# Field sums of an outer product read from PSUM, and outer weights summed in eight pieces

**Profile.** One profiled execution on the slowest core, in us unless ns is written; L12 is line 12 of the kernel. 1 busy time (PEld: TensorE's weight loads), 2 busy tenths in 40 slices (PEclk: granted clock), 3 DMA queues, 4 the chain that ended last, 5 costly groups with the idle time before them and its releaser, 6 DMA issues.

```text
span 707.2 us, 11244 instructions
## 1 busy us (share of the span) xinstructions
PE 542.5 (77%) x4192; PEld 495.0 (70%) x4192; DVE 299.5 (42%) x794; ACT 322.9 (46%) x834; POOL 515.3 (73%) x531
## 2 busy tenths in 40 slices
PE   0335978787877877887887886977889688877887
PEld 0225868687776867777686875867778687877886
DVE  1355535433433543444454433544435254534340
ACT  0450645525444553545545444553536356444440
POOL 5778777777777777777777777777777777777700
PEclk9999979789899988979799898998879798998998
DMA  8614141141514114141321414123151412314130
GB/s 312 212 32 78 25 85 33 31 85 27 89 26 87 28 30 85 26 91 23 63 52 30 84 27 92 24 56 59 26 89 26 91 22 55 62 26 89 28 72 0
DMA packets 55058, 43.83 MB, mean 62 GB/s; under 512 B 9699, under 2 KB 46323, under 8 KB 54515
## 3 DMA queue, kind: packets, MB, share of 16 engines
q1 hardware_dynamic: 38660, 26.84, 17.8%
q0 software_dynamic: 16384, 16.81, 11.5%
HBM read 42.56 MB, written 1.06 MB: 62 GB/s over the span
## 4 chain that ended last, share of the span: by engine, by line
POOL 73%; issue 22%; PE 3%; DMA 1%; ACT 1%; POOLq 0%; DVE 0%; SPq 0%; DVEq 0%
POOL emb L189 72%; PE ps_l L263 1%; PE ps_l L245 1%; PE ps_l L254 1%; POOL pool_gate_out L198 0%; ACT linT L472 0%; DMA emb<-tables,row_no 0%; DMA base_sb<-field_base 0%; PE ps_mlp L275 0%; PE ps_mlp L282 0%; POOLq L53 0%; PE ps_mlp L288 0%; POOLq L208 0%; PE ps_mlp L272 0%; PE ps_t L222 0%
## 5 line engine op out<-in xcount | busy, mean ns | idle before, releaser
L189 POOL DMA_INDIRECT emb<-tables,row_no x512 | 512.2, 1000 | 157.2 <-issue 153.6
L472 ACT COPY linT<-embT 64x256 f32<-64x256 f32 x256 | 162.9, 636 | 302.4 <-DVE embT L390 300.1
L390 DVE COPY embT<-ps_t 128x512 f32<-128x512 f32 x64 | 44.3, 692 | 292.8 <-PE ps_t L222 292.8
L245 PE MATMUL ps_l<-linT,wz_sb 128*128 128x128 f32 x1024 | 158.6, 328 | 11.5 <-DVE wpo_sb L446 11.4
L245 PEld LDWEIGHTS ps_l<-linT,wz_sb 128*128 128x128 f32 x1024 | 153.8, 242 | 17.5 <-issue 17.5
L342 ACT COPY gram<-ps_g 32x64 f32<-32x64 f32 x512 | 136.9, 267 | 54.0 <-PE ps_g L234 47.8
L342 DVE COPY gram<-ps_g 32x64 f32<-32x64 f32 x512 | 135.8, 265 | 41.1 <-PE ps_g L234 35.0
L222 PE MATMUL ps_t<-id_sb,emb 128*128 128x128 f32 x256 | 49.8, 326 | 127.6 <-DMA emb<-tables,row_no 127.6
L263 PE MATMUL ps_l<-pairs,wpo_sb 128*128 128x128 f32 (+1 forms) x1088 | 145.8, 292 | 0.0
L263 PEld LDWEIGHTS ps_l<-pairs,wpo_sb 128*128 128x128 f32 (+1 forms) x1088 | 136.1, 202 | 7.6
L222 PEld LDWEIGHTS ps_t<-id_sb,emb 128*128 128x128 f32 x256 | 32.8, 162 | 137.1 <-DMA emb<-tables,row_no 79.8
(11 more groups left out here) (27 smaller groups left out, 103.0 us busy)
## 6 DMA issues: line engine op xcount, KB each, us to landing
s_rot<-s_scratch SPq DMA_DIRECT2D x16, 544.0 KB, 5.8
emb<-tables,row_no POOLq DMA_INDIRECT x512, 2.4
s_rot<-s_scratch SPq DMA_DIRECT2D x16, 512.0 KB, 8.0
wpo_sb<-wpo_a SPq DMA_DIRECT2D x1, 2176.0 KB, 16.6
wpo_mirror<-wpo_b SPq DMA_DIRECT2D x1, 2176.0 KB, 21.9
wz_sb<-wz_t SPq DMA_DIRECT2D x1, 2048.0 KB, 8.8
wpi_sb<-wpi_t SPq DMA_DIRECT2D x1, 1024.0 KB, 11.2
s_scratch<-s_twice SPq DMA_DIRECT2D x16, 64.0 KB
```

What stands on the lines that cost most here:

```text
L189: nc.gpsimd.indirect_dma_start(out=emb[:, parity, c, :], out_offset=None, in_=rows, in_offset=bass.IndirectOffsetOnAxis(ap=row_no[:, parit ...
L245: nc.tensor.matmul(ps_l1[:, d, :], wz_sb[:, f, d * P:(d + 1) * P], linT[:, parity, f, :], start=(i == 0), stop=False)
L390: nc.vector.tensor_copy(embT[:, j, :], ps_t[:, j % 2, :]).then_inc(embT_ready, 1)
L472: last = nc.scalar.copy(linT[g * E:(g + 1) * E, parity, :, c0:c0 + SQ], src)
```

**Timings so far.**

- time, median of 3: 711.7 us (711.38 to 711.89)
- span of the profiled execution: 707.2 us
- busy share PE / DVE / ACT / POOL: 77% / 42% / 46% / 73%
- chain of waits that ended last: POOL 73%, issue 22%, PE 3%
- start of the first and of the last gather: 4.5 and 673.0 us
- PE idle before transposes, for gathers: 127.6 us
- mean granted TensorE clock: 0.879

**Reference program.**

```python
emb = tables[jnp.arange(F)[None, :], sparse]            # (B, 32, 64)
Lz = jnp.einsum('bfe,dfe->bd', emb, Wz) + bz            # 256 outputs
inner = jnp.einsum('bie,bje->bij', emb, emb)
Lp_inner = jnp.einsum('bij,dij->bd', inner, Wpi) + bpi
s = emb.sum(axis=1)                                     # the field sums
outer = s[:, :, None] * s[:, None, :]
Lp_outer = jnp.einsum('bij,dij->bd', outer, Wpo) + bpo
L1 = Lz + Lp_inner + Lp_outer + B1
deep_x = jnp.concatenate([L1, dense], axis=1)
h = jnp.tanh(deep_x @ W1 + b1)
h = jnp.tanh(h @ W2 + b2)
out = (h @ W3 + b3)[:, 0]
```

**Modification.** ScalarE copies the field sums of a tile to PSUM (`sums_to_psum`, after the last result of the tile before is stored), into the quarter bank that the second layer uses at another time, and `form_pairs` reads them there. The weights and their mirror are added in eight pieces of two chunks each: ScalarE copies a piece of the mirror to one of two PSUM banks, and VectorE adds it from there to the weights. The pieces have all 128 partitions, and so the host sets the chunk of the mirror to zero that has no partner.

```diff
@@ PSUM and semaphores
+        ps_s = ps_mlp[:, DH, :]
+        ps_sum = [ps_l1, ps_mlp]
+        SUM_STEPS = (NR - 1) // 2
+        mirror_in_psum = sem("mirror_in_psum")
+        s_in_psum = sem("s_in_psum")
@@ TensorE
-            pe.wait_ge(wpo_summed, 2)
+            pe.wait_ge(wpo_summed, SUM_STEPS)
@@ VectorE
             def form_pairs(t):
                 dve.wait_ge(rot_loaded, (t * 2 + 2) * DMA_INC)
+                dve.wait_ge(s_in_psum, t + 1)
                 nc.vector.tensor_tensor(pairs[:, 0:NR - 1, :], s_rot[:, 0:NR - 1, :],
-                                        s_twice[:].unsqueeze(1).to_broadcast([P, NR - 1, TB]), ALU.mult)
-                nc.vector.tensor_tensor(pairs[0:E, NR - 1, :], s_rot[0:E, NR - 1, :], s_twice[0:E, :],
+                                        ps_s.unsqueeze(1).to_broadcast([P, NR - 1, TB]), ALU.mult)
+                nc.vector.tensor_tensor(pairs[0:E, NR - 1, :], s_rot[0:E, NR - 1, :], ps_s[0:E, :],
                                         ALU.mult).then_inc(pairs_ready, 1)
...
             dve.wait_ge(wpo_loaded, 2 * DMA_INC)
-            nc.vector.tensor_tensor(wpo_sb[0:E, 1:NR - 1, :], wpo_sb[0:E, 1:NR - 1, :],
-                                    wpo_mirror[0:E, 1:NR - 1, :], ALU.add).then_inc(wpo_summed, 1)
-            nc.vector.tensor_tensor(wpo_sb[E:P, 0:NR - 1, :], wpo_sb[E:P, 0:NR - 1, :],
-                                    wpo_mirror[E:P, 0:NR - 1, :], ALU.add).then_inc(wpo_summed, 1)
+            for i in range(SUM_STEPS):
+                dve.wait_ge(mirror_in_psum, i + 1)
+                both = wpo_sb[:, 2 * i:2 * i + 2, :].rearrange("p c n -> p (c n)")
+                nc.vector.tensor_tensor(both, both, ps_sum[i % 2][:].rearrange("p c n -> p (c n)"),
+                                        ALU.add).then_inc(wpo_summed, 1)
@@ ScalarE
+            def sums_to_psum(t):
+                act.wait_ge(s_ready, t + 1)
+                nc.scalar.copy(ps_s, s_twice[:]).then_inc(s_in_psum, 1)
...
                 store_y(t - 1)
+                sums_to_psum(t)
@@ ScalarE, after the first tile
+            act.wait_ge(wpo_loaded, 2 * DMA_INC)
+            for i in range(SUM_STEPS):
+                if i >= 2:
+                    act.wait_ge(wpo_summed, i - 1)
+                nc.scalar.copy(ps_sum[i % 2][:].rearrange("p c n -> p (c n)"),
+                               wpo_mirror[:, 2 * i:2 * i + 2, :].rearrange("p c n -> p (c n)")).then_inc(
+                                   mirror_in_psum, 1)
+            act.wait_ge(wpo_summed, SUM_STEPS)
+            sums_to_psum(0)
@@ host
-    wpo_b = a["wpo"][:, q, pp].transpose(1, 2, 3, 0).reshape(P, -1, D1)
+    wpo_b = a["wpo"][:, q, pp].transpose(1, 2, 3, 0).reshape(P, -1, D1).copy()
+    wpo_b[:E, 0] = 0.0
```

**After the run.** Change in run time: -4.0%.

The changed kernel takes 682.58 us (median of 4, 681.02 to 684.39), against 711.54 us before (median of 4, 711.18 to 711.89): 29.0 us less, a ratio of 0.960 (95% interval 0.957 to 0.963). The profiled execution is the slowest of the four, 684.39 us with a span of 682.6 us; wherever both are known the time is 1.8 to 1.9 us above the span. By that the profiled execution of before, with its 707.2 us, took about 709.0 us (an estimate) and was a quicker one than the four that were timed, and so the two spans show less of the difference (24.6 us) than the medians do.

The account below looks back on a forecast made before the run. GpSimd's 512 back-to-back gathers were taken as the bound, 73% of the chain of waits. Savings of 6.0 and 20.4 us made 26.4, the other bound was 30.9; 28 us was taken, giving 684 us, range 680 to 691.

Parts of the forecast that it names:

- 6.0 us at the weights: Beside VectorE's two adds of the mirrored weights, gather calls of 3.76 and 4.15 us return to 0.94, removing 6.0 us.
- 20.4 us at the products: Beside the product of the field sums, 1.36 us is removed in each of 15 tiles, 20.4 us.
- The product that was priced: One 2.28 us product of field sums; the call beside it takes 2.30 us, 1.36 us over 0.94.
- Its other bound: Whole excess of the 512 gather calls over 0.94 us each, 512.2 us in all: 30.9 us.
- The 28 us: Total gain taken for the kernel, between the 26.4 us of weights and products and the 30.9 us bound.
- a shorter tile: TensorE, 77% busy with transposes waiting for gathers, follows a 40 us tile in place of 41.4; may give back a little.
- ScalarE's copies: Sixteen copies of the sums, each under a microsecond, done before the rotated sums return from memory, off the path.
- the 34 us after the last gather: The stretch from the last gather to the end of the kernel, 34 us, stays as it was.

**Why the prediction was right.**

The main cause of the 29.0 us (711.54 to 682.58 us): VectorE's operations with two operands in SBUF held GpSimd's gather calls, which set the pace of the whole kernel, and each of these operations now has one operand in PSUM. The calls' busy time fell from 512.2 to 484.6 us, and the last gather starts 27.5 us sooner. With the sums copied by the same ScalarE operation to SBUF in place of PSUM, all else as in the change, the kernel took 705.49 us, and fifteen calls of 2 to 3 us were back. That run settles it for the product, since the two kernels differ in the place of that copy alone. With only the adds of the weights changed the kernel took 703.88 us, and fifteen calls of 1.9 to 2.8 us stayed. For the adds, some 6 of the 29.0 us, it is not shown whether the operand in PSUM or the shorter pieces freed the calls.

- The prediction read the stretched calls (3.76 and 4.15 us beside the adds of the weights, 2.30 us beside a product, in place of 0.94) off the timeline and priced them on the chain: 6.0 us at the weights and 20.4 us at the products. Measured: with the adds of the weights put back alone the kernel took 688.25 us, 5.7 us more than the changed one; the products are 27.6 - 6.0 = 21.6 us of the calls. (Added up call by call in the trace of before they are 22.4 us; the changed kernel's ordinary calls are 0.002 us longer, 1.0 us over all of them.) The product that was priced, at 1.36 us, stood a little under the mean. That it stood so near was luck: a call is held from its start to the product's end, the start moves from tile to tile, and the prices run from 0.95 to 2.04 us. Its other bound, the whole excess of the calls over 0.94 us, 30.9 us, was a little too high because the median call is 0.944 us. The 28 us, chosen between the two bounds without a further reason, met the 27.6 us of the calls.
- It expected that TensorE would follow a shorter tile, 40 us in place of 41.4. It did: from product to product a tile takes 40.1 us in place of 41.5, TensorE's waits for gathers before the transposes fell only from 127.6 to 123.5 us, and GpSimd with the gaps between its calls still holds 94% of the chain of waits, as against 95%.
- It expected that ScalarE's copies would lie off the path. They do: a copy of the sums takes 0.25 us, and the product waits for nothing that it sets; its only idle time, 6.8 us in the last tile, is still for the rotated sums from memory. TensorE's first contraction starts at 59.1 us, after eight adds of 0.7 us, where it started at 61.3 us.
- It held that the 34 us after the last gather would stay. The profiled executions had 34.2 us before and 37.1 us after: the last tile's linear contraction took 9.41 us at a granted clock of 0.78, in place of 7.41 us at 1.00. Nothing that the change does in the last tile is needed for that. With only the adds of the weights changed, the last tile has the instructions of the kernel before, and the stretch took 36.7 us; all five experiments show 36.7 to 37.0 us, also those with fifteen stretched calls. So the 34 us were probably those of one quick execution of the kernel before: by an estimate of 709.0 us (its span of 707.2 us and the 1.8 us by which times stand above spans) it was 2.5 us under the median of 711.54. Why the clock was full in it stays open, and the 1.5 us between the 27.5 us at the last gather and the 29.0 us of the medians were not traced further; they are less than the spread of the executions after (681.02 to 684.39 us).
- What the prediction did not see is that the hold ends with the operation. With the product in four operations of 0.69 us, both operands in SBUF, the kernel took 685.5 us, and 2.9 us of stretch were left, of 22.8 us with the product in one operation. With the mirror of the weights in SBUF and the adds in eight pieces no call was stretched, in 683.35 us; that PSUM was needed for the weights is therefore not shown, nor the opposite, since the calls there fell in step with the pieces: four started within 0.02 us of the start of a piece, and those pieces took 0.71 to 0.73 us where the others took 0.68.

The Trainium skill, in "SBUF — State Buffer", section "SBUF: two separate sides", says that GpSimd and VectorE share a pair of SBUF ports under an exclusive lock, and that a VectorE operation with two SBUF inputs takes it against a GpSimd operation that reads SBUF. The traces agree as far as they show: 1.9 to 3.1 us for a call beside a product from two SBUF operands, 0.95 us beside the same product with one in PSUM. The same section of the Trainium skill also says that whichever of the two starts first has the pair for the whole instruction and the other is blocked. For VectorE the traces show a delay, but a far shorter one than the call: pieces that started together with a call took 0.71 to 0.73 us in place of 0.68, 0.04 us more and not the call's 0.94 us. The sixteen products before, none of which started within 0.03 us of a call, took 2.280 to 2.292 us, calls under way beside them or not.

**To carry to other kernels.**

Where GpSimd's indirect gathers set the pace, look in the timeline for calls that are longer than the median, and for what VectorE does beside them: here a 2.28 us operation with two operands in SBUF cost 0.95 to 2.1 us of the chain each time. Put one of its operands in PSUM by an engine with time to spare, or, where that is no option, split the operation, since a call is held to the end of the operation under way and no further; check that copies and waits stay off the path. Price such a hold from the sum of the calls and not from one of them, because it depends on where in the operation the call starts.

**What was not expected of the hardware.**

- A held call ends a fixed 0.82 us after the end of the operation that held it, in 2.28 us products, in the adds of 4.2 and 4.4 us and in 0.69 us pieces alike. Over its usual 0.944 us it was stretched by anything from 0.05 us (in a piece) to 3.2 us (in an add).
- A call that is under way when the operation starts is not held: before, the call at 109.86 us took 0.94 us although a product started at 109.90.
- Where the two start within some 0.04 us of each other, either can be the one that waits. A call that started 0.04 us after a product was held, for 3.06 us (104.87 and 104.84 us, with the sums copied to SBUF). One that started 0.04 us after an add was not (52.21 and 52.17 us, before), and that add took 4.23 us; the same add took 4.15 us where the call had started 0.03 us ahead of it (with the adds of the weights put back). Where the boundary lies is not shown.
